# Clearing a stage's semaphores inside the next stage, with one barrier between stages in place of two

**Profiler page.** How to read it: one execution, slowest core, us unless ns; L and a number is a source line. 1 busy time by engine, 2 the same in 40 slices (tenths; PEclk the granted TensorE clock), 3 DMA queues, 4 the chain that set the end, 5 groups by cost and what they waited for, 6 DMA issues and landing times. The chain is left out here.

```text
span 1809.9 us, 33702 instructions
## 1 busy us (share of the span) xinstructions
PE 1634.1 (90%) x12767; PEld 848.5 (47%) x12767; DVE 1184.5 (65%) x2084; ACT 883.4 (49%) x1563; POOL 507.8 (28%) x567
## 2 busy tenths in 40 slices
PE   5799999797999996999997999688897999999997
PEld 3433333263333332555553445355554556666564
DVE  4688997466898955888865777798352233333377
ACT  3456776444567754666653666467321122222232
POOL 4535500162653001011101000188154111111155
PEclk9899999899999998999998999799898999999999
DMA  6011000110100001000001999843013763646344
GB/s 242 13 36 37 25 2 2 35 60 13 48 28 11 2 1 47 18 18 12 1 1 50 353 347 362 301 161 121 25 51 118 254 225 131 199 163 201 113 128 140
DMA packets 73648, 185.19 MB, mean 102 GB/s; under 512 B 11034, under 2 KB 14456, under 8 KB 71312
## 3 DMA queue, kind: packets, MB, share of 16 engines
q1 hardware_dynamic: 61728, 151.30, 23.7%
q0 software_dynamic: 9648, 29.12, 5.7%
q10 hardware_dynamic: 2112, 2.62, 0.4%
HBM read 193.33 MB, written 56.40 MB: 138 GB/s over the span
## 5 line engine op out<-in xcount | busy, mean ns | idle before, releaser
L838 ACT ACTIVATE attn_prob<-attn_ps_t 128x512 f32<-128x512 f32 x576 | 312.5, 595 | 162.3 <-PE attn_ps_t L786 160.9
L862 DVE TENSOR_REDUCE attn_mx<-attn_ps_s 128x2 f32<-128x1024 f32 (+3 forms) x304 | 342.6, 1162 | 41.0 <-PE attn_ps_s L767 39.0
L2160 PE MATMUL sparse_ps_g<-wgate,sparse_xT 128*128 128x352 f16 x1128 | 186.6, 316 | 1.6 <-DVE sparse_xT L2228 1.6
L799 PE MATMUL attn_ps_o<-attn_prob,V 128*32 128x256 f32 x2304 | 177.4, 390 | 0.0
L2243 DVE TENSOR_TENSOR sparse_hT<-sparse_ps_h,sparse_hT 128x384 f16<-128x384 f32 x47 | 26.2, 558 | 188.5 <-ACT sparse_hT L2208 188.5
L2160 PEld LDWEIGHTS sparse_ps_g<-wgate,sparse_xT 128*128 128x128 f16 x1128 | 111.1, 99 | 64.2 <-DVE sparse_xT L2228 2.1
L1294 PE MATMUL lin_ps_z<-arena,lin_xT 128*128 128x512 f16 x576 | 134.0, 383 | 1.0 <-DVE lin_xT L1430 0.6
L1013 PE MATMUL ffn_ps_fc<-wfcT,fxT 128*128 128x512 f16 x512 | 121.3, 387 | 4.3 <-PEq L110 4.3
L2214 ACT ACTIVATE y<-sparse_ps_y 128x512 f32<-128x512 f32 x47 | 28.1, 597 | 197.0 <-DMA y_d<-y 112.1
L1044 PE MATMUL ffn_ps_y<-wprojT,ffn_hT 128*128 128x512 f16 x512 | 119.1, 381 | 0.0
L786 PE MATMUL attn_ps_t<-arena,KT 64*128 64x256 f16 x1152 | 112.3, 273 | 6.8 <-ACT attn_prob L838 4.5
(11 more groups left out here) (325 smaller groups left out, 3140.6 us busy)
## 6 DMA issues: line engine op xcount, KB each, us to landing
wgate<-gate_d SPq DMA_DIRECT2D x47, 1408.0 KB
wdown<-down_d SPq DMA_DIRECT2D x47, 768.0 KB
lin_sp_raw<-in_L_ffn_w_gate_up_dram SPq DMA_DIRECT2D x56, 352.0 KB, 5.3
gate_d<-lin_sp_parts SPq DMA_DIRECT2D x56, 352.0 KB, 4.8
y_d<-y SPq DMA_DIRECT2D x47, 256.0 KB, 4.9
down_d<-lin_sp_parts SPq DMA_DIRECT2D x42, 256.0 KB, 5.4
lin_sp_raw<-in_L_ffn_w_down_dram SPq DMA_DIRECT2D x28, 256.0 KB, 5.8
wprojT<-in_L_ffn_w_fc_dram SPq DMA_DIRECT2D x8, 512.0 KB, 9.2
```

The lines of the kernel that those rows point to most:

```text
L799: last = pe.matmul(ps_o[32 * jj:32 * jj + 32, 256 * half:256 * half + 256], V[:, kt, 4 * jg + jj, :], prob[(2 * q + jj // 2) % 4][:, half, ...
L838: act.activation(prob[g % 4][:, par, :, :], ps_t[:, (2 * g + par) % 3, :, :], ACT.Exp, scale=HD ** -0.5).then_inc(exp_done, 1)
L862: dve.tensor_reduce(mx[x % 2][:, c, :, at:at + per], ps_s[:, 2 * (r % 2):2 * (r % 2) + 2, 0:per * n].rearrange("p e (h k) -> p e h k", k=n ...
L2160: last = pe.matmul(ps_g[u][n][rows, :], xT[u][:, a, k, rows], w, start=(k == 0 and i == 0), stop=(k == KC - 1 and i == 2), skip_group_chec ...
```

**Starting point.**

- time, median of 3 runs: 1813.05 us (1812.16 to 1813.52)
- the profiled execution's own time: 1811.66 us
- its span: 1809.9 us
- mean granted TensorE clock: 0.968
- TensorE busy: 1634.1 us, 90% of the span
- VectorE (DVE) busy: 1184.5 us, 65%
- ScalarE (ACT) busy: 883.4 us, 49%
- GpSimd (POOL) busy: 507.8 us, 28%

**Task.**

```python
x = L0_attn_x                                            # (2, 1024, 512)
x = _layernorm(x + _L0_attn_ref(x, wq, wk, wv, wo))      # causal, 32 heads of 16, 8 kv heads, rope
x = _layernorm(x + _L0_ffn_ref(x, w_fc, w_proj))         # ternary weights, quantized activations, gelu, 512-2048-512
x = _layernorm(x + _L1_attn_ref(x, Wqk, Wv, Wu, Wo, ...))  # linear attention: elu features, gate, norm
x = _layernorm(x + _L1_ffn_ref(x, gate_w, w_gate_up, w_down, shared_gate_up, shared_down))
                                                         # 16 experts of width 352, top 2, and a shared expert
```

**Patch.** A stage no longer clears its own semaphores. The list of the stage before is kept in `m.previous`, and GpSimd clears those numbers as the first thing in the block of the stage that follows. A stage's numbers are given back only when the stage behind it has ended, so two stages that follow each other hold different numbers, and a number is zeroed a stage after its last use. The block of its own for the clears remains only at the end of the last stage.

```diff
+def zeroed(pool, held):
+    numbers, first = sorted(s.num for s in held), 0
+    for n in range(1, len(numbers) + 1):
+        if n == len(numbers) or numbers[n] != numbers[n - 1] + 1:
+            pool.sem_clear(range(numbers[first], numbers[n - 1] + 1))
+            first = n
+
 class Phase:
-    def __init__(self, nc, name):
-        self.nc, self.name = nc, name
+    def __init__(self, m, nc, name, last=False):
+        self.nc, self.name, self.m, self.last = nc, name, m, last
...
+    def clear_previous(self, pool):
+        if self.m.previous is not None:
+            zeroed(pool, self.m.previous.held)
+
     def __exit__(self, *e):
-        numbers = sorted(s.num for s in self.held)
-        with self.nc.Block() as block:
-            @block.gpsimd
-            def _(pool):
-                first = 0
-                for n in range(1, len(numbers) + 1):
-                    if n == len(numbers) or numbers[n] != numbers[n - 1] + 1:
-                        pool.sem_clear(range(numbers[first], numbers[n - 1] + 1))
-                        first = n
-        self.sem_ctx.__exit__(*e)
+        if self.m.previous is not None:
+            self.m.previous.sem_ctx.__exit__(*e)
+        self.m.previous = self
+        if self.last:
+            with self.nc.Block() as block:
+                @block.gpsimd
+                def _(pool):
+                    zeroed(pool, self.held)
+            self.sem_ctx.__exit__(*e)
         return self.ctx.__exit__(*e)
...
             @block.gpsimd
             def _(pool):
+                f.clear_previous(pool)
```

More of the change, by code:

```diff
@@ L246, in project_qkv @@
     of = lambda fn: (lambda t: fn(t, t % 2))
-    with Phase(nc, f"qkv{b}") as f:
+    with Phase(m, nc, f"qkv{b}") as f:
         x2 = [f.sb(f"x2{u}", [P, 2, D], F16) for u in range(2)]
@@ L726, in attend @@
     mask_k = m.masks16[:, 1, :][:, None, :]
-    with Phase(nc, f"attn{b}") as f:
+    with Phase(m, nc, f"attn{b}") as f:
         prob = [f.sb(f"prob{u}", [P, 2, 2, 256], F32) for u in range(4)]
@@ L953, in ternary_ffn @@
     NK = FF // P
-    with Phase(nc, "ffn") as f:
+    with Phase(m, nc, "ffn") as f:
         xn = [f.sb(f"xn{u}", [P, D], F32) for u in range(2)]
@@ L1301, in linear_features @@
 def linear_features(nc, m, d):
-    with Phase(nc, "lin") as f:
+    with Phase(m, nc, "lin") as f:
         xT = [f.sb(f"xT{u}", [P, 2, KC, P], F16) for u in range(2)]
@@ L1480, in linear_output_and_route @@
 def linear_output_and_route(nc, m, d):
-    with Phase(nc, "out") as f:
+    with Phase(m, nc, "out") as f:
         w = [f.sb(f"w{u}", [P, D], F32) for u in range(2)]
@@ L1806, in shared_and_combine @@
 def shared_and_combine(nc, m, out):
-    with Phase(nc, "moe") as f:
+    with Phase(m, nc, "moe", last=True) as f:
         half = SharedHalf(f, m, 2, lambda c, k, n: m.ws_g[:, c, k, n, :], lambda c, k, size: m.ws_d[0:size, c, k, :])
@@ L1875, in dispatch @@
     NB = 2 * NT
-    with Phase(nc, "disp") as f:
+    with Phase(m, nc, "disp") as f:
         half = SharedHalf(f, m, 1, lambda c, k, n: m.ws_g[:, c, k, n, :], lambda c, k, size: m.ws_d[0:size, c, k, :])
@@ L2078, in sparse_experts @@
 def sparse_experts(nc, m, d):
-    with Phase(nc, "sparse") as f:
+    with Phase(m, nc, "sparse") as f:
         xg = m.xg
@@ L2336, in build @@
     m = Memory()
+    m.previous = None
     with ExitStack() as ctx:
```

**Forecast.** The prediction took the nine handovers, where every engine waits for the last, as on the path, with TensorE busy 90% and unchanged inside stages. Nine times 0.5 us, 4.5 us off 1813.05, gave 1808.5 us, range 1804.8 to 1811.6.

**After the run.** The kernel needs nearly the same time, 0.33% less.

| | before | after |
|---|---|---|
| median of 12 runs each | 1812.89 us (1808.87 to 1814.28) | 1805.56 us (1804.14 to 1810.91) |
| span of the profiled execution | 1809.9 us | 1804.9 us |
| mean granted TensorE clock | 0.968 | 0.968 |

The ratio is 0.9967, with a 95% interval of 0.9958 to 0.9976: 6.0 us less, between 4.4 and 7.6. The two medians are 7.3 us apart, within that interval. Each profile is of one execution: that of the kernel before took 1811.66 us, 1.2 less than its median, and that of the kernel after 1806.74, 1.2 more than its median.

A forecast was written before the change was run, and what follows sets the result against it.

The forecast's parts named there:

- Whatever stands between the last operation of a stage and the first of the next is on the path: At the nine handovers every engine waits for the last one; gaps of 0.86 to 1.17 us set the end, stages stay untouched.
- About half of the gap for a barrier with its jumps and a little for the clear: 0.45 to 0.6 us: Share of each handover's gap expected to go away; nine times 0.5 us is 4.5 us, 0.25% of 1813.05 us.
- Two gaps, into out and into sparse, may end on a transfer and give nothing back: At the handovers into out and sparse a transfer may set the gap's end, leaving a gain of 3.5 us.
- GpSimd clears at the head of the next stage, perhaps in more ranges; off the path: Added clears at each next stage's head: about 0.1 us, off the path in all but one or two stages.
- The rival that they would hold up GpSimd's first work: Clears delay GpSimd's first work 0.5 us in nine stages, barrier cheap: about 1817 us; slower by over 0.2% had chance 0.06.

**Why the prediction was right, and which term was too small.**

The prediction was 1808.5 us, from 1813.05: nine handovers, 0.5 us less in each. Measured were 1805.56 us against 1812.89, a ratio of 0.9967 (0.9958 to 0.9976), or 6.0 us less. The direction, the place and the mechanism held; the size of a handover's gain, and the share of the clears in it, came out larger.

**The main cause.** Each of the nine handovers between stages has lost its second barrier, and with it the wait of all engines for GpSimd's clears. In the records of the kernel before, the stretch from the release of the first barrier to the release of the second took 0.40 to 0.89 us, 5.06 us over the nine; the change removes all of it, and the spans of the two profiles differ by 4.96 us. That these two agree so closely is partly luck: the execution profiled before was 1.2 us faster than its median, and the one after 1.2 us slower. Putting an empty second barrier back at each handover returned 3.2 us of the 5.06 at the handovers, 0.33 in most. The remaining 1.9 us were the clears: done three times over between the barriers they lengthened the handovers by another 4.6 us and the kernel by 5.3 us.

**"Whatever stands between the last operation of a stage and the first of the next is on the path."** It was. With 27 extra barriers at one handover the kernel took 9.6 us more than the changed one, and with them at the very end 9.1 us more, for 9.9 and 9.8 us in the records.

**"About half of the gap for a barrier with its jumps and a little for the clear: 0.45 to 0.6 us."** This is the term that was mis-sized, though 4.5 us and 5.06 are not far apart: the mean of the nine is 0.56 us, inside those bounds, but single handovers gave 0.40 to 0.89. In the three gaps that were read beforehand, between the last operation of a stage and the first of the next, 0.58 us went of 0.86, 0.61 of 0.91, and 0.88 of 1.17: two thirds or more. The barrier that stays leaves a gap of 0.28 to 0.30 us. The clear was not a little beside the barrier: zeroing 49 numbers kept GpSimd for 0.31 us, and since GpSimd came last to the second barrier, a handover took the time from its first clear's start to its last clear's end and 0.28 us more (0.31 at the one from ffn to lin). With clears of 0.11 us that made 0.40, with one of 0.31 us 0.59.

**"Two gaps, into out and into sparse, may end on a transfer and give nothing back."** It held for out and not for sparse. Between the two releases both gave as much as others, 0.63 and 0.49 us. But in out the first operation of VectorE waits for a transfer that the stage before has issued: it starts 2.04 us behind the first release before and 2.08 after, and the second group of matmuls, which waits for VectorE, 4.58 and 4.63. The 0.63 us were given away again. In sparse the second group of matmuls starts 1.90 us behind the last release in both kernels, so there the 0.49 us stayed. With out left aside, the handovers hold 4.4 us of the 5.06.

**"GpSimd clears at the head of the next stage, perhaps in more ranges; off the path."** The place was judged rightly, the count was not: both programs clear the same sixteen ranges of numbers, with the same shortest, median and longest duration, for the kernel before already gave stages that follow each other different numbers. GpSimd's first work in lin, a memset, slid 0.31 us behind the first weight load. With the clears done three times at the head of each stage the ratio to before was 0.9953 (0.9938 to 0.9968), no slower than the change itself. The rival that they would hold up GpSimd's first work, at 1817 us, is thereby out.

**What stays open.** The timed gain is 6.0 us by the ratio, 4.4 to 7.6, and 7.3 us between the medians; the handovers hold 5.06 us, of which 0.63 is waited away again. The kernel with the clears thrice at the head has the same single barrier and was 8.5 us under before (5.8 to 11.2), which does not hold 5.06. Three barriers more at each handover cost 14 us against the changed kernel for 9.8 us of handovers, and in that profile the stages took 5.4 us more while TensorE stood at half of its clock for 122.9 us in place of 109.2. So something inside the stages moves with the handovers, and the clock is the candidate. The two profiles of before and after do not show it: both have 109.2 us at the lower clock. The clocks of the timed runs point to it: the mean was 0.9690 over the twelve runs of the changed kernel and 0.9698 over the four with the clears thrice at the head, against 0.9666 and 0.9673 over two sets of 19 and 23 runs of the kernel before. Among those 42 runs a clock lower by 0.001 went with about 1.0 us more, by which 0.002 would be worth 2 us, an estimate. Among the twelve runs of the changed kernel time and clock did not go together, and no run shows that the second barrier lowers the clock. That part is not shown. The Trainium skill, in "TensorE: Matmul & The Clock Gate", Part 1, states that the clock gate goes by how busy TensorE has been of late and that one kernel shows different numbers of slow matmuls from run to run. The runs agree with the second: with the same kernel before, the mean granted clock went from 0.964 to 0.971 over the 42 runs.

**What to carry to other kernels.**

Count what all engines stand still for between two stages, and read it from the gap between the last operation of one and the first of the next; here a barrier was mostly 0.33 us and housekeeping on one engine between two barriers was paid by all five. Move such housekeeping to the head of the next stage, on an engine with nothing to do there at once: three passes of it cost nothing in this kernel. Then look at what the next stage waits for first: where that is a transfer issued before the handover, as in out, the gain of the handover is waited away. When small differences in the stages themselves appear with such a change, look at the granted clock, of all runs and not of the one that was profiled, before looking for a cause in the stage.

**What the runs showed of the hardware.**

- Clearing a range of semaphores costs time by its length: 2 numbers 45 to 48 ns, 24 numbers 155 to 159, 49 numbers 302 to 308, that is (308 - 158) / 25 = 6.0 ns for one more number.
- An added empty barrier took 0.326 to 0.358 us from release to release in 80 of 90 places. In the other ten it took 0.53 to 0.76 us, and between the two clears at the handover from ffn to lin before stood 0.32 us, of which 0.03 is left in the kernel after. What these 0.2 to 0.4 us are, no run here shows.
- With the same 12767 matmuls, the time at the lower granted clock varied from 105.8 to 122.9 us over the eight profiles, and the stages' sum from 1803.2 to 1809.8 us. The three profiles with the most time at it, 119.5 to 122.9 us, have the three largest sums.
